# A bank of its own for the new information, and two chunks of the shared network in the gate stage

## What was changed

From unit 4 on, the new information goes to a bank of its own (the second half of pR[1]) instead of back into the candidate's bank; the candidate's next product then waits for the new information rather than for the last product. Unit 5's input and forget products, its gates, logarithm and exponential are placed earlier, around the last projection, and GpSimd's order at unit 4 is changed to fit. The full-precision part of the shared network in the gate stage takes 512 columns (two chunks) instead of 256, four products up ahead of the gate's sums instead of six. The last stage begins at chunk 2, runs 12 products ahead instead of 14, and has other quotas.

```diff
@@ -393,7 +393,12 @@
             rec.add_hidden(2)
-            for n in range(4, B):
+            rec.normalise_input(4)
+            rec.normalise_forget(4)
+            rec.add_gates(5)
+            rec.add_from_first(3)
+            rec.add_hidden(3)
+            for n in range(5, B):
                 if n + 1 < B:
@@ -585,9 +590,16 @@
                 rec.seed(act, 4)
+                nc.scalar.preload_act_table_set("sigmoid_and_others")
+                rec.open_input(act, 5)
                 copy_oT(r + 1)
+                rec.open_forget(act, 5)
+                rec.keep(act, 4)
+                nc.scalar.preload_act_table_set("natural_log_exp_and_others")
+                rec.logarithm(act, 5)
+                rec.seed(act, 5)
                 nc.scalar.preload_act_table_set("sigmoid_and_others")
-                for n in range(4, B):
+                for n in range(5, B):
                     if n + 1 < B:
@@ -802,7 +814,7 @@
                 for n in range(4, B):
-                    if n == LATE_ZEROS:
+                    if n == LATE:
                         rec.constants(dve, True)
@@ -1050,10 +1062,13 @@
                 rec.product(pe, 3, "h")
+                rec.product(pe, 5, "i")
+                rec.product(pe, 5, "f")
                 out_rows(r + 1)
...
                 rec.product(pe, 4, "h")
-                for n in range(5, B):
+                rec.product(pe, 5, "h")
+                for n in range(6, B):
                     for g in "ifh":
@@ -1063,7 +1078,7 @@
 EARLY_UNITS = 4
-LATE_ZEROS = 4
+LATE = 4
 Units = namedtuple("Units", "product open_input open_forget logarithm seed keep add_gates normalise_input normalise_forget "
@@ -1081,7 +1096,7 @@
     early_zeros = room[:, 14 * N + 2 * (T + 1):14 * N + 2 * (T + 1) + T]
-    late_zeros = pR[1][:, 0, 0:T]
+    late_zeros, late_new = pR[1][:, 0, 0:T], pR[1][:, 1]
     banks = [{"i": pA[:], "f": pR[2][:, 0], "h": pR[2][:, 1]}, {"i": pR[0][:, 0], "f": pR[0][:, 1], "h": pO[:]}]
@@ -1102,6 +1117,10 @@
         return banks[which(n)][g]
+
+    def new(n):
+
+        return bank(n, "h") if n < LATE else late_new
@@ -1124,7 +1143,7 @@
             if m is not None:
-                pe.wait_ge(hid_ready, m + 1)
+                pe.wait_ge(hid_ready if m < LATE else new_ready, m + 1)
             elif n == 0:
@@ -1222,11 +1241,13 @@
         dve.wait_ge(in_normed, n + 1)
-        nc.vector.scalar_tensor_tensor(out=bank(n, "h"), in0=bank(n, "h"), scalar=vec("b_h", u, u + 1), in1=ig[:, q],
+        if n > LATE:
+            dve.wait_ge(hid_ready, n)
+        nc.vector.scalar_tensor_tensor(out=new(n), in0=bank(n, "h"), scalar=vec("b_h", u, u + 1), in1=ig[:, q],
                                        op0=ALU.add, op1=ALU.mult).then_inc(new_ready, 1)
...
     def scan_sums(dve, n):
-        pn, q = bank(n, "h"), n % 2
+        pn, q = new(n), n % 2
         dve.wait_ge(kept, n + 1)
@@ -1238,7 +1259,7 @@
         for j in range(2):
-            nc.vector.tensor_tensor_scan(after[:, j, T - 1::-1], half(keep[:, q], j)[:, ::-1], early_zeros if n < LATE_ZEROS else late_zeros,
+            nc.vector.tensor_tensor_scan(after[:, j, T - 1::-1], half(keep[:, q], j)[:, ::-1], early_zeros if n < LATE else late_zeros,
                                          1.0, ALU.mult, ALU.add).then_inc(after_ready, 1)
...
@@ -1269,6 +1290,7 @@
 TOP = 2
+FIRST = 2
@@ -1277,7 +1299,7 @@
     JOBS = TOP * B
-    EARLY = 6
+    EARLY = 4
     TICKS = JOBS * FC
@@ -1291,7 +1313,7 @@
         raw1, raw2 = env["raw1"], env["raw2"]
-        y0 = raw1[:, :, 0:T]
+        y0 = raw1[:, :, 0:FIRST * T]
         up_first, gelu_first, down_first, y_kept = (sem(st, n) for n in ("up_first", "gelu_first", "down_first", "y_kept"))
@@ -1335,6 +1357,7 @@
             py = [ps(routed, f"py{q}", [P, DC, 512]) for q in range(2)]
+            g_first = g[:].rearrange("p (r s) t -> p r (s t)", r=2)
             pgate, ptime = py[1][:, 0, 0:B * NE], py[1][:, 1, 0:B * 2 * NE]
@@ -1371,9 +1394,9 @@
                     act.wait_ge(up_first, f + 1)
-                    if f >= RING:
-                        act.wait_ge(down_first, f - RING + 1)
-                    nc.scalar.activation(g[:, f % RING], ph[f % RING][:, 0:T], ACT.Gelu_apprx_tanh,
+                    if f >= 2:
+                        act.wait_ge(down_first, f - 1)
+                    nc.scalar.activation(g_first[:, f % 2], ph[f % RING][:, 0:FIRST * T], ACT.Gelu_apprx_tanh,
                                          bias=vec("sb1", f, f + 1)).then_inc(gelu_first, 1)
@@ -1384,7 +1407,7 @@
                 act.wait_ge(down_first, FC)
-                nc.scalar.copy(y0, py[0][:, :, 0:T]).then_inc(y_kept, 1)
+                nc.scalar.copy(y0, py[0][:, :, 0:FIRST * T]).then_inc(y_kept, 1)
                 act.wait_ge(b1_ready, 1)
@@ -1537,22 +1560,22 @@
                     for k in range(DC):
-                        i = nc.tensor.matmul(ph[f % RING][:, 0:T], raw1[:, k, f * P:(f + 1) * P], XT[:, k, :, 0:CH],
+                        i = nc.tensor.matmul(ph[f % RING][:, 0:FIRST * T], raw1[:, k, f * P:(f + 1) * P], XT[:, k, :, 0:FIRST * CH],
                                              start=(k == 0), stop=(k == DC - 1))
...
                     for m in range(DC):
-                        i = nc.tensor.matmul(py[0][:, m, 0:T], raw2[:, f, m * P:(m + 1) * P], g[:, f % RING],
+                        i = nc.tensor.matmul(py[0][:, m, 0:FIRST * T], raw2[:, f, m * P:(m + 1) * P], g_first[:, f % 2],
                                              start=(f == 0), stop=(f == FC - 1))
...
                     first_up(f)
-                    if f >= EARLY - 2:
-                        first_down(f - EARLY + 2)
+                    if f >= 2:
+                        first_down(f - 2)
                 pe.wait_ge(gate_in, 1)
@@ -1560,10 +1583,10 @@
                 i.then_inc(gate_mm, 1)
-                for f in range(2, FC):
-                    if EARLY + f - 2 < FC:
-                        first_up(EARLY + f - 2)
-                    first_down(f)
+                for f in range(EARLY, FC + 2):
+                    if f < FC:
+                        first_up(f)
+                    first_down(f - 2)
                 pe.wait_ge(exp_in, 1)
@@ -1623,7 +1646,7 @@
     ITEMS = 6
-    AHEAD, EXTRA, EXTRA_STEPS = 14, 3, 10
+    AHEAD = 12
     st = ExitStack()
@@ -1663,16 +1686,18 @@
-            return (5 if k % 2 == 0 else 7) + (EXTRA if k < EXTRA_STEPS else 0)
+            if k < CH:
+                return (4, 6, 5, 6)[k % 4]
+            return (5 if k % 2 == 0 else 7) - (k % 8 in (2, 3))
         def up_step(c, f):
-            return step_of(FFN * (c - 1) + (ITEMS * (f + 1) if f < 3 else 2 * ITEMS * f - ITEMS))
+            return step_of(FFN * (c - FIRST) + (ITEMS * (f + 1) if f < 3 else 2 * ITEMS * f - ITEMS))
         def down_step(c):
-            return step_of(FFN * c)
+            return step_of(FFN * (c + 1 - FIRST))
         gelus_in, splits_in, adds_in = ({k: [] for k in range(-1, T)} for _ in range(3))
-        for c in range(1, NCH):
+        for c in range(FIRST, NCH):
             for f in range(FC):
...
@@ -1724,8 +1749,8 @@
                         f = n - 2
-                        pe.wait_ge(lo_ok, FC * (c - 1) + f + RING + 1)
-                        if f == 0:
+                        pe.wait_ge(lo_ok, FC * (c - FIRST) + f + RING + 1)
+                        if f == 0 and c > FIRST:
                             pe.wait_ge(x_ready, c)
...
@@ -1803,21 +1828,23 @@
                 s = c % 2
-                if c > 0:
-                    dve.wait_ge(down_ok, FC * c + RING)
+                if c >= FIRST:
+                    dve.wait_ge(down_ok, FC * (c + 1 - FIRST) + RING)
                 dve.wait_ge(staged_done[s], 2 * PRIMED + 2 * (c // 2))
                 for m in range(DC):
-                    y = py[:, m, 0:N] if c > 0 else ex["y0"][:, m, :]
+                    y = py[:, m, 0:N].rearrange("p (b t) -> p b t", b=B)
+                    if c < FIRST:
+                        y = ex["y0"][:, m].rearrange("p (b t) -> p b t", b=B)[:, :, CH * c:CH * (c + 1)]
                     i = nc.vector.tensor_tensor(xc[:, s, m].rearrange("p t b -> p b t"), XT[:, m, :, CH * c:CH * (c + 1)],
-                                                y.rearrange("p (b t) -> p b t", b=B), ALU.add)
+                                                y, ALU.add)
                     i.then_inc(half_added if m == 0 else x_ready, 1)
@@ -1826,7 +1853,8 @@
                 if k < 0:
-                    add_x(0)
+                    for c in range(FIRST):
+                        add_x(c)
                     bias_of_state()
```

More of the change, by code:

```diff
@@ L1249, in scan_first @@
         for j in range(2):
-            nc.vector.tensor_tensor_scan(half(first[:, q], j), half(keep[:, q], j), early_zeros if n < LATE_ZEROS else late_zeros,
+            nc.vector.tensor_tensor_scan(half(first[:, q], j), half(keep[:, q], j), early_zeros if n < LATE else late_zeros,
```

(14 more changed lines are left out.)

## The computation

```python
x = x + attention(x, cond, ...)
# recurrence (L1)
forget, inp = sigmoid(x @ W_f.T + b_f), sigmoid(x @ W_i.T + b_i)
gate_sum = forget + inp + 1e-8
forget, inp = forget / gate_sum, inp / gate_sum
new_info = inp * (x @ W_h.T + b_h)
log_cumprod = cumsum(log(forget + 1e-8), axis=1)
padded = concat([zeros, log_cumprod], axis=1)
scaling = exp(log_cumprod[:, -1:] - padded[:, :-1])
x = x + cumsum(scaling * new_info, axis=1) + exp(log_cumprod) * cond[:, None]
# mixture (L2): two of four experts for each of the 16 sequences
w_be = top2(softmax(gate(mean(x)) , cond))
out = sum_e w_be[e] * mask[e] * (gelu(x @ ew1[e] + eb1[e]) @ ew2[e] + eb2[e])
shared = gelu(x @ sw1 + sb1) @ sw2 + sb2
x = x + out + shared
# tanh recurrence (L3), one step for each of the 256 times
h_t = tanh(x_t @ Wx + b + h_(t-1) @ Wh)
x = x + h
```

## The kernel as it stood

| what | value |
| --- | --- |
| time, median of 3 runs | 1340.15 us (1339.12 to 1341.39) |
| the profiled execution's own time, and its span | 1338.45 us, 1336.7 us |
| TensorE, VectorE, ScalarE, GpSimd busy | 1224.2, 883.9, 627.6, 332.9 us |
| 500 to 560 us (recurrence): TensorE, VectorE, GpSimd busy, granted clock | 42.71, 42.48, 41.84 us of 60; 0.91 |
| new information of unit 4 starts, of unit 15 starts, last product of unit 15 starts | 473.89, 564.81, 569.28 us |
| gate stage starts, VectorE's inputs for the gate's sums start, TensorE starts those sums | 572.46, 582.89, 583.36 us (2.21 us idle before them) |
| first experts' products on TensorE | 0.21 us apart from 598.8 to 602.8 us, 0.12 us from 603.0 us on |
| 1100 to 1200 us (last stage): TensorE busy, granted clock | 100.00 us of 100, 1.00 |
| a step there with work between, a step of the tail at full clock | 1151.26 to 1152.66 us, 1306.23 to 1307.30 us |

### Profiler output for the unedited kernel

The page is one execution under the profiler, slowest core; times in us unless marked ns, Lnnn a source line. Parts: engine busy times, 40 slices in busy tenths (PEclk is TensorE's granted clock), DMA queues, the critical chain, the costliest instruction groups (busy, mean ns, idle before and its releaser), DMA issues. The chain is left out here.

```text
span 1336.7 us, 34688 instructions
## 1 busy us (share of the span) xinstructions
PE 1224.2 (92%) x14200; PEld 978.4 (73%) x14200; DVE 883.9 (66%) x2063; ACT 627.6 (47%) x1176; POOL 332.9 (25%) x311
## 2 busy tenths in 40 slices
PE   3789999999999777569999999999999999999995
PEld 2466766666665332259999999999978888888883
DVE  6788887888775867767666666666655555555552
ACT  2377777777777666523333333333323333333331
POOL 1446465655542577700000000000000000000000
PEclk9799999999999888889999999999999999999995
DMA  9012332323120100029999999999900000000000
GB/s 352 1 50 95 115 101 88 129 72 121 49 96 33 63 0 1 0 87 398 397 389 365 370 361 362 370 366 364 345 2 19 11 19 11 19 11 18 11 19 18
DMA packets 82508, 190.41 MB, mean 142 GB/s; under 512 B 4144, under 2 KB 15536, under 8 KB 82096
## 3 DMA queue, kind: packets, MB, share of 16 engines
q1 hardware_dynamic: 82352, 188.21, 39.0%
HBM read 162.76 MB, written 25.17 MB: 141 GB/s over the span
## 5 line engine op out<-in xcount | busy, mean ns | idle before, releaser
L1394 ACT ACTIVATE g<-ph,b 128x256 f32<-128x256 f32 x256 | 121.3, 474 | 255.4 <-PE ph L1583 255.4
L681 DVE TENSOR_REDUCE mx<-pR 128x4 f32<-128x1024 f32 x128 | 156.4, 1225 | 63.8 <-PE pR L887 62.3
L1800 DVE STREAM_TRANSPOSE preT<-pr 128x64 f32<-128x64 f32 x256 | 63.9, 250 | 163.5 <-PE pr L1695 163.0
L1775 ACT ACTIVATE hs<-preT 128x32 f32<-128x32 f32 x256 | 58.7, 229 | 210.6 <-DVE preT L1800 210.6
L1503 DVE CAST ghi<-g 128x256 fp32r<-128x256 f32 x256 | 74.7, 292 | 125.0 <-ACT g L1394 124.8
L1581 PE MATMUL ph<-xhi,w 128*128 128x256 f32 x512 | 145.9, 285 | 6.5 <-DMA w<-weight_halves 6.5
L1599 PE MATMUL py<-ghi,w 128*128 128x256 f32 x512 | 145.5, 284 | 0.5 <-DVE glo L1505 0.5
L1582 PE MATMUL ph<-xlo,w 128*128 128x256 f32 x512 | 145.7, 285 | 0.0
L1583 PE MATMUL ph<-xhi,w 128*128 128x256 f32 x512 | 145.7, 284 | 0.0
L1600 PE MATMUL py<-glo,w 128*128 128x256 f32 x512 | 145.0, 283 | 0.0
L1601 PE MATMUL py<-ghi,w 128*128 128x256 f32 x512 | 144.9, 283 | 0.0
(11 more groups left out here) (226 smaller groups left out, 2947.1 us busy)
## 6 DMA issues: line engine op xcount, KB each, us to landing
w<-weight_halves SPq DMA_DIRECT2D x132, 1024.0 KB, 8.1
weight_halves<-wparts SPq DMA_DIRECT2D x40, 512.0 KB, 3.8
modw<-in_ew SPq DMA_DIRECT2D x32, 256.0 KB, 4.7
xn<-in_x_tok SPq DMA_DIRECT2D x4, 1024.0 KB, 12.0
XT<-in_x_dm SPq DMA_DIRECT2D x2, 2048.0 KB, 14.8
out_dm<-raw SPq DMA_DIRECT2D x16, 256.0 KB, 2.0
modw<-in_sw SPq DMA_DIRECT2D x8, 256.0 KB, 4.2
raw<-in_sw SPq DMA_DIRECT2D x2, 1024.0 KB, 6.3
```

The costliest lines, as they stand in the source:

```text
L681: nc.vector.reduce_max(mx[:, :, 2 * j:2 * j + 2].rearrange("p t s -> p s t"), pR[k][:].rearrange("p s (t k) -> p s t k", t=TC), AX.X).then ...
L1394: nc.scalar.activation(g[:, t % RING], ph[t % RING][:, 0:T], ACT.Gelu_apprx_tanh, bias=b1[:, n, f:f + 1]).then_inc(gelu_done, 1)
```

## Expected

VectorE and GpSimd were to pace the recurrence, and a fully busy TensorE the last stage. From 1340 us, -21 (recurrence), +3 (gate stage and experts) and -11 (last stage) gave 1311 us, range 1302 to 1321.

## On the chip

The kernel now needs 2.6% less time.

The changed kernel took 1305.2 us (median of 4 runs, 1304.1 to 1307.15) beside 1340.25 us for the kernel before: a ratio of 0.974 with a 95% interval of 0.9723 to 0.9757. The forecast was 1311 us. The profiled execution took 1305.88 us with a span of 1304.1 us; before, 1338.45 and 1336.7 us.

The account below looks back on a forecast made before the run.

Parts of the forecast that it names:

- The rhythm of the recurrence: Recurrence from unit 4: own bank ends TensorE's wait, VectorE and GpSimd set the pace, 6.5 us a unit against about 8.3.
- The start of the late units: Around units 4 and 5: unit 5's earlier start gains a little more, doubled scalar work ahead of the projection takes some back.
- The gate stage: Before the experts: doubled full-precision products add about 14 us to TensorE, idle time absorbs part, about 5 us come out behind.
- the next one: Start of the experts: TensorE begins warm, saving the 1.9 us that 20 products took too long.
- The last stage: End of kernel: 94 fewer shared products inside its steps at 0.12 us, steps of 1.28 us above the 1.06 us chain: -11 us.
- The second addition at its start: Start of the final stretch: the added addition hides behind GpSimd's fill; no separate time given.
- The way to the other side: Recurrence: TensorE stays at lower clock, three products take 10.3 us, adding some 22 us, near 1354 us; chance of slower 0.03.

## Afterwards

### Why the prediction was right

The forecast was 1311 us in a range of 1302 to 1321; 1305.2 us was measured, and 1309.85 us when the kernel was run again on another occasion, beside 1340.3 us for the kernel before both times. **The main cause of the gain is the own bank for the new information.** With that bank alone taken back, the changed kernel took 1326.4 us, and the recurrence from unit 3 to the gate stage 106.6 us instead of 87.9 in one trace of the changed kernel and 88.9 in another: 17.7 to 18.7 us hang on the bank. (The profiled executions of the two kernels are 21.0 us apart; 2.7 us of that lie in the last stage, where TensorE's clock fell in the one with the bank taken back.)

**The rhythm of the recurrence: right.** The claim was that VectorE, with 6.30 us of work for a unit, idled 4.2 us in every second one because TensorE's candidate product waited for the last product of the unit two before, and the gate products queued behind it; with the bank the units were to come 6.5 us apart. They come 6.40 us apart, VectorE and GpSimd are busy for 48.6 and 48.9 of 50 us, and TensorE waits 0.99 us at most. The eleven distances from unit 4 to unit 15 shrank from 90.9 to 72.7 us, 18.2 us (the estimate was 11 x 1.8 = 20). The forecast named the wait alone. Behind each wait of 4.7 us four matmuls also took 3.5 to 3.7 us instead of 2.0, at half speed, and that went with the wait; how the 4 us saved in each pair of units divide between the two no run separates.

**The start of the late units: mis-sized.** The sum gave the earlier placement of unit 5's work little, "a little more" less the work added ahead of the projection, some 1 us net. Unit 4's new information starts 6.3 us sooner after unit 3's, 5.3 us in a second trace. Not unit 5 but unit 4 gains: GpSimd used to add unit 5's gates first, waiting 11.0 us for ScalarE, with unit 4's normalising behind; now unit 4's comes first. Unit 5 then starts 8.5 us after unit 4, 2.1 us more than the rhythm, which takes a part back. With the order alone put back, the bank kept, the kernel took 1311.6 us, unit 4 started 13.2 us after unit 3 again, and the rhythm stayed at 6.4 us. From unit 3 to the gate stage that kernel took 91.4 us, so the order is worth 2.5 to 3.5 us beside the bank. In all the recurrence brought 24.5 us in the first trace and 23.5 in the second, not 21.

**The gate stage: right in its first half, wrong in its second.** TensorE has 32 full-precision products of twice the width; 14 us of added work were to fill 8.3 us of idle time and leave 5, and the experts start 4.7 us later after the gate stage's beginning. The number fits better than its sum: 14 less 8.3 is 6, and the work added was 13.1 us (TensorE busy for 30.7 us of the stage after, for 17.7 of 26.0 before), while all of the idle time was filled. The step that failed is the next one: the forecast took 1.9 us off again because the experts begin with TensorE at full clock, 1.00, where before their first 20 products went at half of it, 0.21 us apart. The expert stage took 372.6 us against 372.8 from its first product to its last: nearly nothing came of it. In the changed kernel VectorE paces the first expert job, since it works out the coefficients between the splits of the values: TensorE waited 1.6 us for split values. (In the kernel before the order on VectorE is the same, and the last of these waits, 0.5 us in both kernels, ends 14.8 us behind the first expert product there and 14.6 us here; that VectorE paces the job there too is read from the trace and was not tried.) With the coefficients moved ahead, where VectorE was idle for 8.3 us, those waits fell to 0.2 us and the stage to 369.5 us, and side by side the medians were 1305.9 and 1309.9 us, though the intervals of their ratios overlap a little.

**The last stage: right.** 94 products fewer inside the steps at 0.12 us gave 11 us, and it got 11.9 us shorter, with steps mostly of 1.26 to 1.41 us still above the 1.06 us of the chain over VectorE and ScalarE. The second addition at its start hid, as forecast: VectorE's four additions end at 954.16 us and GpSimd's fill at 954.17. With the shared part alone put back the kernel took 1313.6 us, where 1305.2 and 11.9 less 4.7 us give 1312.4, and its last stage took 363.3 us again.

**The way to the other side** was a TensorE that stays at its lower clock through the recurrence. It went the other way: the granted clock rose from 0.90 (473.9 to 558.6 us) to 1.00 (480 to 530 us), and the waits of 4.7 us, each of which was followed by matmuls at half speed, are gone. The Trainium skill ("TensorE: Matmul & The Clock Gate", Part 1, "What's actually happening") says that the default state is the throttled one and activity releases it; the trace agrees: behind waits of 0.99 us in each unit the clock is at 2.4 GHz, behind those of 4.7 us it was at 1.2 GHz.

In sum the forecast asked for 29 us and the spans differ by 32.6 us: 3.5 us more from the recurrence, 1.5 us less from gate stage and experts, 0.9 us more from the last stage, and 0.7 us from the stretch up to unit 3, which was not forecast. Part of the closeness is therefore misses that cancel.

What stays open: the stretch up to unit 3 varied from 458.8 to 462.4 us between the eight traces, and the same kernel had medians of 1305.2 and 1309.85 us on two occasions, so that terms of a few us aren't told by the times alone; the figures here for single stretches rest on traces.

### What to carry to other kernels

Where one engine's program order holds several chains, look at what a blocked instruction keeps behind it: the product that waited for a bank held up the gate products queued behind it, and GpSimd's sum held up the normalising. A result written in place ties the bank to the last reader of the result; a second bank ties it to the first reader of the operand. And before counting a warmer or faster engine as a gain, check which engine paces that stretch: a cheap move of work into another engine's idle time may be what lets it through.

### What the runs showed of the hardware

Between the last expert product and the last stage TensorE idles for 1.7 us. In four of eight traces its granted clock stayed at 1.00 behind that; in the other four it fell to 1.2 GHz 0.5 to 1.3 us after work had begun again and stayed there for some 7 us (granted clock 0.66 over the first 10 us), and the last stage took 354.2 to 354.3 us. The same two-chunk last stage without the fall took 351.6 and 352.1 us. The same kernel did both: 351.6 us in one trace, 354.2 us in another. A difference of 2.6 us between two traces is therefore no effect of a change until the clock at that point has been looked at.

The same happens at the last projection. TensorE had idled for 2.6 us before its eight matmuls in every kernel with the new order. In three traces the clock fell to 0.50 while they ran, and they took 3.1 to 3.6 us; in three it had fallen before them, and they took 3.75 us. Between the five of these traces that also have the own bank, the start of unit 4 differs by 1.0 us with it: 7.6 us behind unit 3 in the first case, 8.6 us in the second.
